# Writing out the outer loop over four images in a fused attention and convolution kernel

### Which function is being tuned?

```python
# layer 0
q = jnp.einsum('oc,bcn->bon', wq, xf) + bq[None, :, None]
k = jnp.einsum('oc,bcn->bon', wk, xf) + bk[None, :, None]
v = jnp.einsum('oc,bcn->bon', wv, xf) + bv[None, :, None]
scores = jnp.einsum('bdi,bdj->bij', q, k)
attn = jax.nn.softmax(scores, axis=-1)
out = jnp.einsum('bcj,bij->bci', v, attn)
return out.reshape(b, c, h, w) + x
...
# layer 1
x1, x2 = (x[:, :E // 2], x[:, E // 2:])
q_l = conv2d(x1, wq, bq, pad=1) * BNS
k_l = conv2d(x1, wk, bk, pad=1) * BNS
v_l = conv2d(x1, wv, bv, pad=1) * BNS
q_h = spectral_transform(x2, w_st1, w_stfu, w_st2) * BNS
k_h = conv2d(x2, wk2, bk2, stride=2, pad=1) * BNS
v_h = conv2d(x2, wv2, bv2, stride=2, pad=1) * BNS
attn_h = channel_attn(q_h, k_h, v_h, temperature)
attn_l = channel_attn(q_l, k_l, v_l, temperature)
attn_h = upsample2x_align(attn_h)
attn = jnp.concatenate([attn_h, attn_l], axis=1)
return conv2d(attn, w_out, b_out)
```

### What was edited?

On each of the five engines the loop over images is written out by the program that builds the kernel, so b is a number and no register. The inner loops over chunks (c2) and query groups (g) stay loops.

```diff
@@ SyncE
-            with sp.Fori(0, B - 1) as b:
+            for b in range(B - 1):
@@ TensorE
-            with pe.Fori(0, B) as b:
+            for b in range(B):
@@ ScalarE
-            with act.Fori(0, B) as b:
+            for b in range(B):
@@ VectorE
-            with dve.Fori(0, B) as b:
+            for b in range(B):
@@ GpSimd
-            work(0, True)
-            with pool.Fori(1, B) as b:
-                work(b, False)
+            for b in range(B):
+                work(b, b == 0)
```

### What does the profiler show before the change?

The page is one execution under the profiler, slowest core; times in us unless marked ns, Lnnn a source line. Parts: engine busy times, 40 slices in busy tenths (PEclk is TensorE's granted clock), DMA queues, the critical chain, the costliest instruction groups (busy, mean ns, idle before and its releaser), DMA issues.

```text
span 2934.0 us, 58917 instructions
## 1 busy us (share of the span) xinstructions
PE 2846.8 (97%) x20372; PEld 2654.8 (90%) x20372; DVE 2098.2 (72%) x3563; ACT 1551.4 (53%) x2770; POOL 584.5 (20%) x770
## 2 busy tenths in 40 slices
PE   6999999999899999999989999999998999999998
PEld 5899999998699999999779999999977999999997
DVE  5777777686767777768777777776867777776676
ACT  4555555634555555553455555555345555555534
POOL 2245001460300000236130000023512000011351
PEclk9999999999999999999999999999999999999999
DMA  2200000100300000010020000001012000000101
GB/s 76 80 12 8 0 0 0 56 2 4 113 1 0 0 0 0 0 56 1 30 87 1 0 0 0 0 0 56 1 48 70 1 0 0 0 0 0 56 1 58
DMA packets 22783, 60.05 MB, mean 20 GB/s; under 512 B 1890, under 2 KB 4196, under 8 KB 21348
## 3 DMA queue, kind: packets, MB, share of 16 engines
q1 hardware_dynamic: 22628, 58.14, 5.7%
HBM read 37.36 MB, written 20.77 MB: 20 GB/s over the span
## 4 chain that ended last, share of the span: by engine, by line
PE 88%; DVE 5%; issue 4%; DMA 1%; ACT 1%; DVEq 0%; POOL 0%; SPq 0%; ACTq 0%; POOLq 0%
PE ps L426 17%; PE ps L428 17%; PE ps L427 16%; PE ps L350 8%; PE ps L357 7%; PE ps L338 7%; PE ps L340 6%; PE ps L339 6%; DVE mx L992 1%; PE ps L468 1%; PE ps L344 1%; PE ps L363 1%; DMA out<-stage 1%; DVE vlo L962 1%; DMA image<-x 1%
## 5 line engine op out<-in xcount | busy, mean ns | idle before, releaser
L426 PE MATMUL ps<-vhi,ring 128*128 128x258 f32 x4096 | 1160.8, 283 | 0.7
L962 DVE TENSOR_TENSOR ring<-ps,ring 128x512 fp32r<-128x512 f32 x1084 | 740.1, 683 | 585.4 <-ACT ps L816 567.9
L428 PE MATMUL ps<-vhi,ring 128*128 128x258 f32 x4096 | 1157.4, 283 | 0.0
L427 PE MATMUL ps<-vlo,ring 128*128 128x256 f32 x4096 | 1153.2, 282 | 0.0
L815 ACT ACTIVATE ring<-ps 128x512 fp32r<-128x512 f32 x1024 | 613.9, 599 | 842.6 <-PE ps L350 842.6
L427 PEld LDWEIGHTS ps<-vlo,ring 128*128 128x128 f32 x4096 | 776.0, 189 | 44.7
L426 PEld LDWEIGHTS ps<-vhi,ring 128*128 128x128 f32 x4096 | 777.1, 190 | 36.3 <-DVE stage L1060 6.5
L428 PEld LDWEIGHTS ps<-vhi,ring 128*128 128x128 f32 x4096 | 776.6, 190 | 0.0
L816 ACT ACTIVATE ps<-ps 128x512 f32<-128x512 f32 x1024 | 608.6, 594 | 0.0
L986 DVE TENSOR_REDUCE mx<-ps 128x1 f32<-128x512 f32 x896 | 591.6, 681 | 1.2 <-PE ps L357 1.1
L350 PE MATMUL ps<-qk 128*128 (+1 forms) x1024 | 414.0, 405 | 8.8 <-DVE ring L962 6.2
(11 more groups left out here) (232 smaller groups left out, 3963.2 us busy)
## 6 DMA issues: line engine op xcount, KB each, us to landing
image<-x SPq DMA_DIRECT2D x32, 512.0 KB, 4.5
out<-stage SPq DMA_DIRECT2D x64, 256.0 KB, 2.4
vhi<-d_store SPq DMA_DIRECT2D x4, 1952.0 KB, 8.4
vlo<-d_store SPq DMA_DIRECT2D x4, 1952.0 KB, 12.7
stage<-weights SPq DMA_DIRECT2D x4, 488.0 KB, 3.8
d_store<-whi SPq DMA_DIRECT2D x1, 1952.0 KB, 6.3
d_store<-wlo SPq DMA_DIRECT2D x1, 1952.0 KB, 12.4
stage<-weights SPq DMA_DIRECT2D x6, 288.0 KB, 2.9
```

The lines of the kernel that those rows point to most:

```text
L426: pe.matmul(ps[:, qt, 0:VC], hi, vhi_t[:, t, :], start=(t == 0), stop=False)
L427: pe.matmul(ps[:, qt, 0:C], hi, vlo_t[:, t, :], start=False, stop=False)
L428: last = pe.matmul(ps[:, qt, 0:VC], lo, vhi_t[:, t, :], start=False, stop=(t == NT - 1))
L962: return dve.tensor_tensor(o, a, f(b_), ALU.subtract)
```

### How long did it take before?

| what | before |
|---|---|
| median time | 2936.04 us |
| the profiled execution's own time | 2935.83 us |
| its span in the trace | 2934.0 us |
| instructions in the span | 58917 |
| TensorE matmuls busy | 2846.8 us (97%) |
| VectorE busy | 2098.2 us (72%) |
| ScalarE busy | 1551.4 us (53%) |
| GpSimd busy | 584.5 us (20%) |
| share of TensorE in the chain that ended last | 88% |
| share of "issue" in that chain | 4% |
| packets and MB of the instruction queues q8, q14 | 78, 1.28 MB; 77, 0.63 MB |

### Did it help?

The edit hardly moved the run time (-0.21%).

| | before | loop written out |
|---|---|---|
| median of 20 runs | 2936.02 us (2934.34 to 2938.92) | 2930.38 us (2924.08 to 2934.66) |
| ratio | | 0.9979, 95% interval 0.9972 to 0.9986 |
| the profiled execution's own time | 2935.83 us | 2930.31 us |
| its span in the trace | 2934.0 us | 2928.3 us |
| instructions in the span | 58917 | 56392 |

The medians differ by 5.6 us (0.19%); the ratio's estimate is 0.21% faster, with 0.14 to 0.28% as its interval, so the gain is clear of noise but sits at the edge of 0.2%. The written-out kernel's runs are more spread: 10.6 us from the fastest to the slowest, where the kernel before has 4.6 us.

A forecast was written before the change was run, and what follows sets the result against it. TensorE was taken to bound the kernel. Seams (6 to 7.5 us) plus shorter wait set-up (4 to 6 us) gave 10 to 13.5 us off 2936.0, so about 2924 us, range 2913 to 2932 us.

The forecast's parts named there:

- the likeliest case: Whole kernel: faster by over 0.2%, chance 0.78; within 0.2% had 0.17 and slower 0.05.
- Attention stays: One image's attention stretch: TensorE busy 518.5 of 519 us, same matmuls in the same order, so it should not move.
- Seams, 2 to 2.5 us each: From one image's end to the next's start: removing the jump back saves 2.0 to 2.5 us each, 6 to 7.5 in all.
- ScalarE's stop as the one on the path: At the three seams: ScalarE stands at its loop line for 3.01, 2.51 and 2.52 us, 8.0 in all, on the path.
- GpSimd's stop of 2.24 us: At the second seam: GpSimd stands ahead of the next image's first cast, costing TensorE 1.34 us; counted only in part.
- The arithmetic of the waits, 4 to 6 us in all: Projections and stretch before the seam: shorter wait set-up on ScalarE, VectorE and SyncE saves perhaps 1 to 1.5 us per image.
- The stretch before the seam: Ahead of each seam: TensorE idle 4.4 of 137 us, part of which shorter wait set-up could take back.
- The way to the other side, a stream of instructions that runs dry: Four bodies without jumps: instructions run dry, 3 to 4 stops of 2.5 us on TensorE, about 2945 us; slower had 0.05.

### Why was the prediction right or wrong?

The measured 2930.4 us lies inside the 2913 to 2932 us that were given, in the predicted direction, but the gain is 5.6 us where 12 us were expected. Whether it is over 0.2%, as the likeliest case said, stays at the edge: the ratio gives 0.21%, the medians 0.19%.

**The main cause of the outcome.** Writing the loop out takes about 2.5 us from each of three seams between images, by taking away the jumps back; part of it is given back because the next image's second pair of chunks, whose load SyncE issues behind the last four stores, then becomes what the seam waits for. With the jumps of TensorE, ScalarE and VectorE taken from two seams only and the register arithmetic kept, the seams without a jump were 145.5 us long and the one with a jump 148.0 us; all were 148 us before. In the written-out kernel's trace two seams are 145.0 us, but the first is 148.9 us: TensorE waited 3.3 us there on a chain from that load, and in the next two stretches of 5 us its granted clock was 0.76 and 0.56. With the load issued ahead of the stores the first seam was 144.9 us and the kernel took 2924.3 us, 12 us off the time before. The same earlier load with the loops kept brought nothing (2938.6 us), though ScalarE's stop at its jump was longer there, 3.9 us against 2.6 us at the first seam, for a reason that no run shows.

**Attention stays: right.** Seven query groups and layer 1 take 578.5 to 578.8 us in both kernels.

**Seams, 2 to 2.5 us each: the size of the jump was right, the step after it failed.** The prediction let ScalarE go on as soon as TensorE's first projection was there. It did: its first evacuation at the first seam begins at 752.01 us and began at 755.54 us. But the prediction ended its look there. Once ScalarE has evacuated that chunk, it casts a chunk that is still on its way, and in order behind that cast stand the evacuations that VectorE and TensorE need. In the kernel before this cast came at 758.75 us, and the jump's stop covered the load; now ScalarE stands ready 2.4 us before its cast can begin at 757.9 us. That the load is queued behind the stores could be read in the code of SyncE, and its place behind them in the trace of before (stores from 737.04 us for 16.45 us, the load at 753.74 us). In the profiled pair the three seams gave 5.2 us, where 6 to 7.5 us were expected.

**ScalarE's stop as the one on the path: wrong as the only one.** The chain named it three times, with 8.0 us; ScalarE's own idle time there was 2.55, 2.04 and 2.05 us, 6.6 us in all. With ScalarE alone written out the median was 2.6 us lower, with an interval that reaches over no gain at all; with all engines but ScalarE it was 4.8 us lower, with all 5.6 us. A chain of waits shows the wait that ended last. Other engines jump at the same seam and were nearly as late: in the kernel before TensorE stood for 1.44 us and VectorE for 1.15 us after their own jumps at the first seam. GpSimd's stop of 2.24 us, which the prediction counted at the second seam, isn't needed for the loss: where GpSimd alone of the computing engines had no jump, that seam was still 148.0 us. How the rest divides between ScalarE, VectorE and TensorE no run separates.

**The arithmetic of the waits, 4 to 6 us in all: mis-sized.** In the first image, which begins without a jump back, the way from TensorE's first matmul to the end of the first query group took 122.17 us with registers, 121.39 us without, and 121.85 us without and with the load moved, each with the clock at 1.00 where it had fallen in the kernel before: 0.3 to 0.8 us. At a seam it is at most 0.3 to 0.7 us (145.5 us with registers and no jump, 144.9 to 145.1 us with neither), as a low clock lies in that difference too. By these figures an estimate for four images is 1 to 3 us. The stretch before the seam, of which I had hoped for a part of its 4.4 us, shows 132.67 us busy in 137 us after 132.63 us before.

**The way to the other side, a stream of instructions that runs dry: did not happen.** Instruction packets fell from 155 to 113, and no stop of the kind is in the chain. Its sum did not hold either: 3 to 4 stops of 2.5 us are 7.5 to 10 us, which does not eat a gain of 10 to 13.5 us, so 2945 us did not follow from it.

**What the jump costs.** The engines stand still right after the loop's own instruction, and fetch more instructions for it. The packets of one instruction queue fell from 77 to 65 when ScalarE alone no longer jumped, to 55 when all others no longer did, and to 43 when none did. The Trainium skill says in "Runtime: NRT & Kernel Launch", section "Instruction fetch mechanics", that prefetch is sequential, and that a taken branch to a target outside the current window of two pages forces a fetch of the target page by DMA before execution can go on. The trace agrees as far as it goes: the stops stand at the jump back over a whole image, the packets fall with the jumps, and in the attention stretch, with the short jumps of the loop over query groups, TensorE is busy for 518.6 of 519 us.

**How the sum came to fit.** The late load cost about 6 us (2930.4 to 2924.3 us when it was moved), and that is nearly the whole distance between 12 and 5.6 us. That the kernel with the load moved lands on 12 us does not confirm the sum: in its trace the three seams give 9.3 us of 9.9 us (444.2 us before, 434.9 us then), more than the 6 to 7.5 us for the seams and less than the 10 to 13.5 us for everything. A term for the jumps that was somewhat low and one for the arithmetic that was too high made up for each other, and the range of 19 us took in the load that nobody had counted. That part was luck.

### What carries over to other kernels?

The jumps back over a long body cost about 2.5 us at each seam here, all engines together, so writing out an outer loop of few turns is worth that much per turn where the seam is not covered by other work; the arithmetic of counts was worth 0.8 us or less per image (one trace of each kernel). Before counting such a gain, go one more step along the freed engine's program and ask whether the data of its next instruction is already there: an in-order engine that waits for a load holds up everything behind it, and a load that is issued behind the stores in the program is late exactly when the engines get faster. And when one wait vanishes from a chain, try the two sides of it apart (this engine alone, all but this engine) before the whole gain is put down to it.

### What did the runs show of the hardware that was not expected?

A wait of TensorE at the same place sometimes had a fall of the granted clock behind it and sometimes none, and its length alone does not tell which. The waits of 1.2 and 1.5 us in the written-out kernel had none, and its 3.3 us had one, to 1.2 GHz for part of the next 10 us. In the kernel with two images per turn waits of 1.30 and 1.39 us had one (0.66 and 0.69 in the stretch of 5 us), and with eight added matmuls behind it a wait of 1.69 us had none and one of 1.24 us had one. What the fall costs differs too. The first seam with the 3.3 us was 4.1 us longer than with the load moved, 2.4 us of it there already when the wait ended. The seams with waits of 1.30 and 1.39 us were 145.5 and 145.6 us, only 0.3 to 0.7 us longer than those at full clock.

Such falls wander: the kernel before had one in the first image's projections (0.79 from 38 to 46 us), the written-out one at its first seam instead. The mean granted clock of the written-out kernel's 20 runs is 0.992 in the three fastest (2924.1 to 2926.7 us) and 0.989 or 0.990 in the four slowest (2932.0 to 2934.7 us), so its wider spread goes with the clock.
